# Another order of the same operations in the four engines' lists of an audio tower

### What does this kernel compute?

```python
# token stage
x_sp = conv(x, conv_w, taps=3, per channel) + conv_b
x_mixed = einsum('btc,dc->btd', swap(x_sp), lin_w) + lin_b + emb.mean(axis=0)
h = layernorm(x_mixed) * ln_g + ln_b
# attention stage, on n = layernorm(h)
WQ, WK, WV = n @ kernel[0], n @ kernel[1], n @ kernel[2]
QK = einsum('bso,bto->bst', WQ, WK)
c0 = argmin(sum(QK, axis=2)[0])
A = softmax(QK / 8), with row c0 set to zero
h = h + A @ WV
# feed-forward stage, on m = layernorm(h)
h = h + gelu(m @ tril(W1).T + b1) @ tril(W2).T + b2
```

### What was edited?

Every list holds the same calls with the same waits as before, in another order. On ScalarE each of first_tap(1), (2) and (3) moves one place or more ahead. On VectorE the taps of blocks 2 and 3 come earlier, and those of block 5 later. On TensorE project_bias and project_half stand at other places, row_sums and turn_n1(2) come ahead of block 4, and the feed-forward pieces are interleaved otherwise with the last attention batches. On GpSimd the order of the constants, masks, beta and b2 additions and second roots changes. The diff below is cut to the constants, the first calls and the last calls of the lists.

```diff
--- before.py
+++ after.py
@@ -299,26 +299,23 @@
                 pool.affine_select(out=w, in_=w, compare_op=ALU.is_ge, fill=0.0, base=0,
                                    pattern=[[1, D]], channel_multiplier=-1).then_inc(tri_ready, 1)
 
-            pool.memset(lin_blk[:, :], 0.0).then_inc(blk_zeroed, 1)
+            pool.memset(cen[:, :], -1.0 / D).then_inc(cen_filled, 1)
+            pool.memset(neg_half[:, :], -0.5).then_inc(roots_consts, 1)
+            pool.memset(pv_sb[0][0:H, T:PV].rearrange("p (a d) -> p a d", a=2)[:, :, D:DV], 1.0).then_inc(v0_ones, 1)
             pool.memset(x_all[:, :, 0:1], 0.0).then_inc(pads_zeroed, 1)
             pool.memset(x_all[:, :, T + 1:T + 2], 0.0).then_inc(pads_zeroed, 1)
-            pool.memset(pv_sb[0][0:H, T:PV].rearrange("p (a d) -> p a d", a=2)[:, :, D:DV], 1.0).then_inc(v0_ones, 1)
-            pool.memset(neg_half[:, :], -0.5).then_inc(roots_consts, 1)
+            pool.memset(ident[:, :], 0.0).then_inc(ident_zeroed, 1)
+            pool.memset(lin_blk[:, :], 0.0).then_inc(blk_zeroed, 1)
             pool.memset(eps[:, :], EPS).then_inc(roots_consts, 1)
-            pool.memset(ident[:, :], 0.0).then_inc(ident_zeroed, 1)
-            pool.memset(cen[:, :], -1.0 / D).then_inc(cen_filled, 1)
             pool.wait_ge(ident_zeroed, 1)
...
             head_root_1(1)
+            pool.memset(neg_ones[:, :], -1.0).then_inc(neg_ones_ready, 1)
+            mask(0)
             head_root_x(2)
-            mask(0)
             head_root_1(2)
+            pool.iota(token_col[:, :], pattern=[[1, 2]], base=0, channel_multiplier=2,
+                      allow_small_or_imprecise_dtypes=True).then_inc(token_ready, 1)
+            head_root_1(3)
+            mask(1)
             add_beta(2)
-            head_root_1(3)
...
@@ -564,152 +564,152 @@
             project_first(1)
             qk_product()
             project_bias(1)
+            wv_centre()
+            qk_centre(0)
             project_half(1, 0)
-            qk_centre(0)
             project_half(1, 1)
-            wv_centre()
-            project_bias(3)
             qk_centre(1)
             project_bias(2)
             project_half(2, 0)
             project_half(2, 1)
+            project_bias(3)
             turn_n1(0)
+            project_half(3, 1)
             project_half(3, 0)
             queries(0)
-            project_half(3, 1)
+            values(0)
             turn_n1(1)
-            values(0)
             scores(0)
             queries(1)
             values(1)
+            row_sums()
+            turn_n1(2)
             project_bias(4)
             project_half(4, 0)
-            row_sums()
-            turn_n1(2)
-            scores(1)
             project_half(4, 1)
             queries(2)
             values(2)
-            project_bias(5)
-            project_half(5, 0)
+            scores(1)
             turn_n1(3)
-            project_half(5, 1)
             turn_a(0)
             scores(2)
             queries(3)
             values(3)
+            project_bias(5)
+            project_half(5, 1)
             turn_n1(4)
+            project_half(5, 0)
             attend(0)
-            scores(3)
+            turn_n1(5)
             turn_a(1)
             queries(4)
...
-            turn_n1(15)
+            turn_n2(1)
+            attend(11)
             queries(14)
             values(14)
-            attend(11)
+            turn_n1(15)
+            scores(13)
             turn_a(12)
             scores(14)
-            turn_n2(0)
             queries(15)
-            turn_a(13)
             values(15)
             attend(12)
-            turn_n2(1)
+            turn_a(13)
             scores(15)
-            turn_a(14)
+            turn_n2(2)
             attend(13)
-            turn_n2(2)
             up(0)
             up(1)
+            turn_n2(3)
+            turn_n2(4)
+            turn_a(14)
+            up(2)
+            up(3)
+            turn_a(15)
             attend(14)
-            turn_n2(3)
             down(0)
-            turn_a(15)
-            up(2)
-            turn_n2(4)
+            up(4)
             down(1)
+            turn_n2(5)
+            down(2)
             attend(15)
-            turn_n2(5)
-            up(3)
-            up(4)
-            down(2)
+            down(3)
             turn_n2(6)
-            down(3)
-            down(4)
             up(5)
             turn_n2(7)
+            down(4)
             up(6)
+            turn_n2(8)
             down(5)
             up(7)
-            turn_n2(8)
+            up(8)
             down(6)
-            up(8)
             down(7)
             down(8)
...
@@ -841,25 +841,25 @@
             nc.scalar.activation(emb_c[:, :], emb_b, ACT.Identity, bias=neg_mean[:, 0:1]).then_inc(emb_centred, 1)
             act.wait_ge(means_ready, 2)
             act.wait_ge(blk_zeroed, 1)
+            first_tap(1)
             for b in range(2):
                 half = slice(b * C, (b + 1) * C)
                 nc.scalar.activation(lin_blk[half, b * D:(b + 1) * D], lin_t[half, :], ACT.Identity,
                                      bias=neg_mean[half, 1:2]).then_inc(lin_ready, 1)
             out_constants()
-            first_tap(1)
+            first_tap(2)
             squares(0)
             out_cb()
-            first_tap(2)
+            first_tap(3)
             squares(1)
             out_qk(0)
-            first_tap(3)
             out_qk(1)
+            out_wv()
             squares(2)
             squares(3)
             normalize_1(0)
+            squares(4)
             out_qk(2)
-            out_wv()
-            squares(4)
             out_n1t(0)
             squares(5)
             normalize_1(1)
...
             exps(13)
+            out_pv(15)
             exps(14)
-            out_pv(15)
-            out_n2t(0)
             out_at(13)
+            out_n2t(1)
+            out_n2t(2)
             exps(15)
-            out_n2t(1)
-            out_at(14)
             gelu(0)
             gelu(1)
-            out_n2t(2)
-            out_at(15)
             out_n2t(3)
+            out_at(14)
             out_n2t(4)
             gelu(2)
-            out_n2t(5)
+            out_at(15)
             gelu(3)
             gelu(4)
+            out_n2t(5)
             out_n2t(6)
             gelu(5)
             out_n2t(7)
...
@@ -1105,166 +1105,166 @@
                 nc.vector.tensor_tensor(hb_all[:, k, tiles, :], y_ps[j][:, 0:count, :], hb_all[:, k, tiles, :], ALU.add)\
                     .then_inc(y_ready, 1)
 
-            nc.vector.memset(warm_l[:, :], 1.0 / 128).then_inc(warm_ready, 1)
-            nc.vector.memset(warm_r[:, :], 1.0).then_inc(warm_ready, 1)
             nc.vector.memset(ones_row[:, :], 1.0).then_inc(ones_row_ready, 1)
             nc.vector.memset(mean_w[0:C, :], 1.0 / C).then_inc(mean_w_ready, 1)
+            nc.vector.memset(warm_l[:, :], 1.0 / 128).then_inc(warm_ready, 1)
+            nc.vector.memset(shares_b[0:64, :], 1.0 / 32).then_inc(shares_ready, 1)
+            nc.vector.memset(warm_r[:, :], 1.0).then_inc(warm_ready, 1)
+            nc.vector.memset(shares_b[64:128, :], 1.0 / 64).then_inc(shares_ready, 1)
             nc.vector.memset(mean_w[C:, :], 1.0).then_inc(mean_w_ready, 1)
-            nc.vector.memset(shares_b[0:64, :], 1.0 / 32).then_inc(shares_ready, 1)
-            nc.vector.memset(shares_b[64:128, :], 1.0 / 64).then_inc(shares_ready, 1)
             dve.wait_ge(landed_tok, 16)
             dve.wait_ge(pads_zeroed, 2)
             own_tap(0)
             second_tap(0)
             third_tap(0)
             second_tap(1)
+            second_tap(2)
             third_tap(1)
-            second_tap(2)
+            third_tap(2)
             scale_x(0)
             head_beta(0)
+            second_tap(3)
             moments_1(0)
             gather_1(0)
+            third_tap(3)
             scale_x(1)
-            third_tap(2)
             head_beta(1)
-            second_tap(3)
             moments_1(1)
             gather_1(1)
-            third_tap(3)
             scale_x(2)
             scale_x(3)
             head_beta(2)
             head_beta(3)
             moments_1(2)
             gather_1(2)
+            moments_1(3)
             second_tap(4)
+            gather_1(3)
+            third_tap(4)
             scale_x(4)
-            third_tap(4)
             scale_x(5)
-            moments_1(3)
+            find_best()
             row_max(0)
-            gather_1(3)
-            find_best()
-            second_tap(5)
+            find_place()
             moments_1(4)
-            third_tap(5)
             moments_1(5)
             gather_1(4)
             gather_1(5)
-            find_place()
-            row_max(1)
             place_number()
...
+            gather_2(11)
             row_max(15)
-            gather_2(11)
+            normalize_2(4)
             moments_2(12)
             residual(13)
-            residual(14)
-            normalize_2(4)
+            gather_2(12)
```

(264 more changed lines are left out.)

1 line of the change is left out of this document (removed).

### Where does the old version spend its time?

How to read it: one execution, slowest core, us unless ns; L and a number is a source line. 1 busy time by engine, 2 the same in 40 slices (tenths; PEclk the granted TensorE clock), 3 DMA queues, 4 the chain that set the end, 5 groups by cost and what they waited for, 6 DMA issues and landing times.

```text
span 93.2 us, 2018 instructions
## 1 busy us (share of the span) xinstructions
PE 86.9 (93%) x568; PEld 74.3 (80%) x568; DVE 73.5 (79%) x291; ACT 70.7 (76%) x220; POOL 47.6 (51%) x70
## 2 busy tenths in 40 slices
PE   4999789999999999999999999999999999999920
PEld 1356667898999999999999999989996978877820
DVE  4338899996999799599998899699995595887530
ACT  2798699998999999799888938898649965526500
POOL 7108988657564454639529984542009204229200
PEclk9999999999999999999999999999999999999999
DMA  1891000000000000000000000000000003067353
GB/s 16 227 329 67 0 0 0 7 0 0 7 0 0 0 0 4 7 0 0 4 0 0 4 0 7 0 0 0 0 0 0 7 0 110 25 194 217 100 155 88
DMA packets 3845, 3.67 MB, mean 39 GB/s; under 512 B 425, under 2 KB 3834, under 8 KB 3834
## 3 DMA queue, kind: packets, MB, share of 16 engines
q1 hardware_dynamic: 3482, 3.23, 12.3%
q10 hardware_dynamic: 352, 0.30, 1.1%
HBM read 1.49 MB, written 2.05 MB: 38 GB/s over the span
## 4 chain that ended last, share of the span: by engine, by line
PE 81%; DVE 4%; POOL 3%; ACT 3%; DMA 3%; issue 1%; DVEq 0%; POOLq 0%
PE bank_o L520 15%; PE bank_s L495 15%; PE bank_at L507 8%; PE bank_pv L471 7%; PE bank_s L556 7%; PE bank_pv L480 7%; PE bank_nt L546 4%; PE bank_x L393 4%; PE bank_x L534 4%; PE bank_nt L460 4%; PE bank_pv L546 3%; DMA tok_w<-tok_dram 3%; POOL root_head L237 2%; PE bank_o L393 1%; PE bank_x L386 1%
## 5 line engine op out<-in xcount | busy, mean ns | idle before, releaser
L520 PE MATMUL bank_o<-pv,at_sb 125*125 125x129 f32 x128 | 16.8, 273 | 0.0
L263 POOL TENSOR_TENSOR root<-mv,neg_half 125x8 f32<-125x8 f32 (+2 forms) x6 | 7.7, 1281 | 16.9 <-DVE mv L1089 16.9
L520 PEld LDWEIGHTS bank_o<-pv,at_sb 125*125 125x125 f32 x128 | 15.7, 187 | 0.6 <-issue 0.5
L495 PE MATMUL bank_s<-n1t,pv 128*125 128x250 f32 x64 | 16.1, 374 | 0.0
L813 ACT ACTIVATE a<-bank_s,neg_max 125x250 f32<-125x250 f32 x32 | 13.3, 477 | 2.3 <-DVE neg_max L1065 2.3
L821 ACT ACTIVATE at_sb<-bank_at 125x500 f32<-125x500 f32 x16 | 9.5, 595 | 3.2 <-PE bank_at L507 2.7
L495 PEld LDWEIGHTS bank_s<-n1t,pv 128*125 128x125 f32 x64 | 10.8, 187 | 0.8
L287 POOL TENSOR_TENSOR h_all<-h_all,rows_sb 125x512 f32<-125x512 f32 x6 | 7.7, 1275 | 6.7 <-DVE h_all L1036 6.7
L293 POOL TENSOR_TENSOR hb_all<-h_all,rows_sb 125x512 f32<-125x512 f32 (+1 forms) x9 | 10.4, 1174 | 1.0 <-DVE h_all L1076 1.0
L256 POOL TENSOR_TENSOR root_all<-mv_all,neg_half 125x8 f32<-125x8 f32 (+1 forms) x6 | 9.3, 1542 | 3.3 <-DVE mv_all L1060 3.2
L1065 DVE TENSOR_REDUCE neg_max<-bank_s 125x2 f32<-125x500 f32 x16 | 10.7, 666 | 0.1
(11 more groups left out here) (142 smaller groups left out, 186.8 us busy)
## 6 DMA issues: line engine op xcount, KB each, us to landing
out_dram<-hb_all SPq DMA_DIRECT2D x7, 224.0 KB
x_all<-x_dram SPq DMA_DIRECT2D x8, 125.0 KB, 3.2
w_sb<-weights_dram SPq DMA_DIRECT2D x1, 192.0 KB, 3.9
out_dram<-hb_all SPq DMA_DIRECT2D x6, 26.0 KB
tok_w<-tok_dram ACTq DMA_DIRECT2D x1, 130.0 KB, 2.9
w_sb<-weights_dram SPq DMA_DIRECT2D x1, 128.5 KB, 3.4
out_dram<-hb_all ACTq DMA_DIRECT2D x1, 112.0 KB
out_dram<-hb_all SPq DMA_DIRECT2D x1, 112.0 KB
```

What stands on the lines that cost most here:

```text
L495: last = nc.tensor.matmul(s_ps[b % 2][:, a, :], p_sb(b)[:, a * H:(a + 1) * H], n1t[b % 2][:, :], start=True, stop=True)
L520: last = nc.tensor.matmul(o_ps[:, a, 0:DV], at_sb[:, c, a * H:(a + 1) * H], v_sb(b, c), start=(c == 0), stop=(c == 1))
```

### What were the times without the change?

| what | value |
|---|---|
| median of 3 executions | 98.14 us (94.65, 98.89, 98.14) |
| the profiled execution: time / span | 94.91 us / 93.2 us |
| TensorE matmul (PE) busy | 86.9 us (93%) |
| VectorE (DVE) busy | 73.5 us (79%) |
| ScalarE (ACT) busy | 70.7 us (76%) |
| GpSimd (POOL) busy | 47.6 us (51%) |
| granted TensorE clock | 1.00 |
| four-tile down / up / turn_n2 in the chain | 0.88 / 0.84 / 0.43 us |
| attend / scores / queries in the chain | 0.89 / 0.84 / 0.44 us |

### What was expected?

The prediction took TensorE to bound the kernel after a head of some 13 us. Head +0.8 us and last pieces 0 us summed to +0.8 us, of which +0.5 us was kept: 98.6 us, between 94.4 and 100.3 us.

### Did it help?

New time over old: 1.0169, so slower.

The changed kernel is slower, by less than 2%: the ratio to the kernel before is 1.0169, with a 95% interval of 1.0145 to 1.0194, which is 1.6 us. It compares 96.39 and 96.07 us with one execution of before, 94.65 us; against the mean of the 13 such executions of before that stand beside all the runs here, 94.77 us (94.54 to 95.25 us), the loss is 1.5 us. In many executions of every kernel here TensorE works at half the rate until some 13 to 16 us (the slow head, told at the end) and the time is some 4 us longer, so the comparisons use only executions without it, and the medians of all, 98.53 us against 98.52 us, hide the loss.

A forecast was written before the change was run, and what follows sets the result against it.

The forecast's parts named there:

- The kernel is bound by TensorE: From 16 to 86 us TensorE is always busy; reordering cannot shorten its 75.1 us chain, only move its ends or open gaps.
- The middle has no cost of its own: Between head and tail: no cost entered; its longer lead may absorb some of +0.8 us, so +0.5 us is kept.
- The head costs 0.8 us: Start of the kernel: net +0.2 us from later squares(0) and earlier taps, plus two waits of 0.3 us, about +0.8 us.
- The first step of that sum: Head, ScalarE: first_tap(2) before squares(0) runs at 7.10 us again, so squares(0) and GpSimd's splits start about 1.0 us later.
- The second step: Head: VectorE's early taps give 0.8 us back, as TensorE no longer waits for the last one.
- the two waits of 0.3 us each: Head, TensorE: turn_n1(1) and turn_n1(2) each wait 0.3 us for GpSimd's roots.
- In the tail the later attend(15) just fits: Tail: 4.1 us of TensorE work before turn_n2(8), against 8.3 us, just fits an estimated 3.5 us chain through residual(15).
- The last down, finish and store stay as they are: End of the kernel: these last pieces are unchanged, 0 us.
- The rival: Head: early taps start TensorE's gapless stretch 2 us sooner if block 2 lands in time, 96.1 us; chance of faster 0.15.

### Why the prediction came near and where it missed

The forecast was a loss of 0.5 us, from 98.1 to 98.6 us, and the median came out at 98.53 us. That closeness is luck. Some executions take some 4 us longer, and the profiled ones of this kind show TensorE at half the rate until some 13 to 16 us. Three of the four of before were such (98.14 to 99.36 us) and two of the four after (100.66 and 100.93 us), so the median after is halfway between these and 96.39 us, and no execution after took about 98.5 us. Without the slow head the kernel takes 96.2 us instead of 94.7 us, a loss of about three times the forecast, and the larger part comes from a stretch that the forecast put at nothing.

The main cause of the slowdown is a new stall of TensorE near 68 us. The new list of VectorE has two normalize_2 calls ahead of the row maximum that ScalarE's exps(13) and TensorE's turn_a(13) wait for, and the new list of GpSimd runs two additions beside them, which stretches the two calls from 0.68 and 0.67 us to 1.08 and 1.58 us. TensorE's wait of 0.88 us, 1.04 us in the chain, is not there before. With the row maximum alone put ahead of the second normalize_2 the ratio fell from 1.0169 to 1.0051 (interval 1.0001 to 1.0100). With the two additions alone put earlier, the calls took 0.68 and 0.65 us and the stall was gone.

- **The kernel is bound by TensorE, so a new order can only move its start and its end or open gaps.** Right. TensorE is busy for 86.8 us after and 86.9 us before, and the loss is gaps and a later start. One reading under it was too broad: ScalarE had no gap between 28 and 34 us before (6.00 of 6.00 us).
- **The middle has no cost of its own, and its lead may take up part of the head's loss, so 0.5 us is kept of 0.8 us.** This is the step that failed. The middle was put at 0 us without its calls being followed. It took up nothing of the head's 0.38 us, and it opened the gap of 1.04 us near 68 us, the largest. The forecast was 0.5 us, the loss 1.6 us by the ratio.
- **The head costs 0.8 us.** Right in direction, too large in the span: scores(0) ended 0.38 us later. The first step of that sum, squares(0) 1.0 us later since the block-2 tap would run at 7.10 us again, measured 0.47 us. The tap ran at 6.42 us; at 7.10 us before it had stood behind squares(0) and out_cb, and had not been waiting for its copy. A start time read from a timeline is not a landing time. The second step, 0.8 us given back by VectorE's earlier taps, did not come: TensorE's wait of 0.4 us for the last tap is gone, but its wait for GpSimd's split_low grew from 0.5 to 0.9 us. Neither came the two waits of 0.3 us each: turn_n1(1) took 0.40 us for a piece of 0.22 us, but 0.41 us before too, and turn_n1(2) ran at 18.31 us directly behind row_sums. The forecast left out that GpSimd itself would be slower: from its first call after squares(0) to the end of split_low it took 4.18 us instead of 3.68 us. What made it so was not isolated. The taps were not shown to be the cause: with ScalarE's three taps alone put back the kernel took 96.28 and 96.25 us, as long as the changed one. With the whole head and the row maximum put back it took 94.61 us against 94.72 us, and with the taps, the two warm-up memsets and the row maximum 95.14 us against 94.90 us, on one execution each. So the head's part is some 0.4 to 0.6 us and its cause stays open.
- **In the tail the later attend(15) just fits.** Right. turn_n2(8) did not wait, with half as much TensorE work ahead of it.
- **The last down, finish and store stay as they are.** Nearly. They gave back about 0.5 us of the 1.42 us that TensorE was late. Before, the last down had waited for its gelu, and the store ahead of the last had held ScalarE's queue for 0.83 us; after, that one took 0.35 us.
- **The rival, 2 us faster if the taps come early enough.** It did not come: TensorE's gapless stretch began at 11.94 us instead of 13.28 us, but had more of the token stage's work still to do: from there to the end of scores(0) it was 4.98 us instead of 3.26 us. It could not start sooner, as GpSimd's split_low ended at 11.79 us instead of 10.81 us.

GpSimd's part in the stall can be followed by the rows. An add_b2 took 1.27 us from 58.38 us. At that length the first of the two in the changed kernel, from 63.20 us, would end at 64.47 us; normalize_2(2), issued at 63.95 us, ends at 65.03 us, 0.56 us after that. The two additions end at 66.15 us, and normalize_2(3) ends at 66.70 us, 0.55 us after them. Each call thus behaves as if it started only when the addition was over. A later one did so too: from 71.78 us, beside an addition begun at 71.72 us, it took 1.75 us.

The Trainium skill states this in SBUF — State Buffer, section Who interferes with whom: a VectorE instruction with two inputs in SBUF contends with a GpSimd instruction that reads SBUF, and contention on the ports that the two share is an exclusive lock. The trace agrees for the additions, with 1.08 and 1.58 us beside them against 0.68 and 0.65 us without them. Beside a root it shows no such hold: before, two normalize_2 calls ran from 62.53 us in 1.25 us, while a root of GpSimd that had begun at 61.74 us lasted 1.65 us.

### What carries over to other kernels?

When lists are reordered, follow for each new place the calls that the busiest engine waits for, and look at what stands ahead of them on the other engines: here one row maximum behind two calls that did not need to hurry, both held by another engine, cost about 1 us. A call's length in one order is not its length in another. Two-input calls of VectorE and GpSimd over the same memory should be laid side by side on a timeline first. Where a queue is full to the end, its gaps in a new order come from the others' lists, and the middle has to be costed as carefully as the head.

### What was not expected of the hardware?

The same kernel had two times, the one before about 94.8 and 98.9 us, and the two differ in TensorE's rate in the head. The chain of waits of the changed kernel with its taps put back, in an execution with the slow head (start us, length us, what):

```profile
3.91 0.43 PE bank_pv L369
4.34 1.57 PE bank_at L402 x2
...
14.20 1.72 PE bank_x L393 x4
...
18.15 0.87 PE bank_o L393 x4
```

And the chain of the changed kernel in one without it:

```profile
12.34 0.86 PE bank_x L393 x4
13.21 0.21 PE bank_o L386
```

The same four L393 instructions take 1.72 us at 14.20 us in the first and 0.86 us in the second, and 0.87 us in the first as well from 18.15 us on. A warm-up matmul of 512 bf16 columns takes 0.43 us and the L386 matmul, as long, 0.21 us: 512 columns in these times are about 1.2 and 2.4 GHz, the two levels. TensorE had been busy since 1.60 us in both, with six warm-up matmuls in 2.74 us, and the matmuls that follow at 4.3 us already differ (1.64 against 1.16 us). The granted clock column reads 1.00 for the head of both, so here the level is read from the matmuls' lengths. Of the kernel before, 20 of 33 executions had the longer time. The profiled executions link the two: the eight in which the two L379 matmuls took 1.9 us spanned 97.4 us or more, and the three in which they took 1.0 us spanned 93.2 to 94.1 us. The order of the head, early or late warm-up, did not decide it: with either there were executions of both kinds. What does was not settled.

The Trainium skill says in TensorE: Matmul & The Clock Gate, section What's actually happening, that the number of matmuls run at the low rate differs from run to run of one kernel. The runs here agree, and it is worth 4 us of 95.
